# Scan states and weighted products in one ring of nine tiles, sums five steps behind, ranks in two parts

**Trace summary.** The page is one execution under the profiler, slowest core; times in us unless marked ns, Lnnn a source line. Parts: engine busy times, 40 slices in busy tenths (PEclk is TensorE's granted clock), DMA queues, the critical chain, the costliest instruction groups (busy, mean ns, idle before and its releaser), DMA issues. The chain is left out here.

```text
span 17327.5 us, 183376 instructions
## 1 busy us (share of the span) xinstructions
PE 12727.0 (73%) x51055; PEld 6038.5 (35%) x51055; DVE 14500.3 (84%) x19156; ACT 8965.1 (52%) x16380; POOL 12387.8 (71%) x10756
## 2 busy tenths in 40 slices
PE   6777777777777777777777746777777777777776
PEld 3333333333333333333333312333333333333333
DVE  5888888888888888888888755888888888889898
ACT  4555655555555555555565534444444444444443
POOL 3777777777777777777777744777777777777776
PEclk9899998999989999999999867888888888888887
DMA  2333333333433333333333335666666666666665
GB/s 55 93 96 98 96 98 98 97 94 97 102 93 93 98 99 96 96 98 98 97 98 93 92 89 139 185 187 184 184 186 185 187 189 185 185 186 185 184 188 155
DMA packets 1297935, 2234.90 MB, mean 129 GB/s; under 512 B 713341, under 2 KB 759125, under 8 KB 1284629
## 3 DMA queue, kind: packets, MB, share of 16 engines
q1 hardware_dynamic: 896022, 1090.20, 24.8%
q0 software_dynamic: 368640, 1076.24, 22.0%
q10 hardware_dynamic: 32256, 56.64, 1.1%
HBM read 1493.27 MB, written 275.76 MB: 102 GB/s over the span
## 5 line engine op out<-in xcount | busy, mean ns | idle before, releaser
L1616 POOL DMA_INDIRECT G<-corners,idx x5184 | 4962.6, 957 | 2039.5 <-issue 1546.4
L1376 POOL TENSOR_TENSOR hc<-h,crep 128x768 f32<-128x768 f32 x2304 | 4179.5, 1815 | 2327.7 <-DVE h L1153 1319.0
L1137 DVE TENSOR_TENSOR ps<-dxr,ps 128x768 f32<-128x768 f32 x2304 | 2186.5, 949 | 1163.3 <-PE ps L748 1149.1
L1153 DVE TENSOR_TENSOR_SCAN h<-decay,carry,ps 128x768 f32<-128x768 f32 x1536 | 2776.6, 1808 | 146.5 <-ACT decay L968 86.3
L759 PE MATMUL ps<-hc,sel 128*96 128x512 f32 (+1 forms) x6144 | 2562.3, 545 | 377.4 <-POOL hc L1376 221.1
L968 ACT ACTIVATE decay<-dtr,a_neg 128x768 f32<-128x768 f32 x2304 | 2117.8, 926 | 336.1 <-DVE h L1153 320.6
L748 PE MATMUL ps<-bq,pick 128*128 128x512 bf16 (+1 forms) x4608 | 1240.9, 354 | 1032.1 <-DVE h L1153 799.1
L1905 DVE TENSOR_TENSOR G<-G,ps 128x1152 f32<-128x1152 f32 (+1 forms) x1152 | 1724.8, 1497 | 0.0
L759 PEld LDWEIGHTS ps<-hc,sel 128*96 128x96 f32 x6144 | 1015.7, 181 | 1624.3 <-issue 1204.7
L1647 PE MATMUL ps<-cols_t,w_def 128*96 128x384 f32 x3456 | 1360.9, 555 | 178.5 <-ACT prow L1835 172.4
L865 PE MATMUL ps<-xcp,w_local 128*96 128x384 f32 x3456 | 1422.2, 533 | 40.7 <-POOL xcp L1350 39.2
(11 more groups left out here) (243 smaller groups left out, 23747.6 us busy)
## 6 DMA issues: line engine op xcount, KB each, us to landing
crep<-c_rows SPq DMA_DIRECT2D x3072, 96.0 KB
dtr<-rel SPq DMA_DIRECT2D x2304, 96.0 KB, 2.2
dxr<-one_e SPq DMA_DIRECT2D x2304, 96.0 KB
corners<-prow SPq DMA_DIRECT2D x1536, 72.0 KB
G<-corners,idx POOLq DMA_INDIRECT x5184
x_in<-in_x SPq DMA_DIRECT2D x32, 864.0 KB, 6.6
local_all<-local_c ACTq DMA_DIRECT2D x192, 144.0 KB, 2.0
sim<-sorted_rows SPq DMA_DIRECT2D x32, 864.0 KB, 6.3
```

The lines of the kernel that those rows point to most:

```text
L1137: dve.tensor_tensor(drive, dxr[:, q % 2, cg, :], drive, ALU.mult).then_inc(S["s_drive"], 1)
L1153: dve.tensor_tensor_scan(along(h[:, v % HR, :], k), along(decay[:, v % 3, :], k), along(wide(bank_of("step", v % STEPS), P), k), first, AL ...
L1376: pool.tensor_tensor(hc[:, v % HC, :], h[:, v % HR, :], crep[:, g % CRING, :], ALU.mult).then_inc(S["s_weighted"], 1)
L1616: pool.indirect_dma_start(M["G"][:, slot(g), k, :], None, table(r), bass.IndirectOffsetOnAxis(M["idx"][side(r)][:, t, k:k + 1], 0)).then_i ...
```

**Starting point.**

| what | value |
|---|---|
| median of three runs | 17350.16 us (17348.66 to 17357.04) |
| profiled execution, its own time | 17329.28 us |
| its span in the trace | 17327.5 us |
| TensorE / VectorE busy | 12727.0 us (73%) / 14500.3 us (84%) |
| ScalarE / GpSimd busy | 8965.1 us (52%) / 12387.8 us (71%) |
| `rank_s` copies (line 1242), one in a lap | 32, from 184.8 to 9877.4 us |
| four of them in 7990.7 to 8928.6 us | one lap in 312.6 us (937.9 / 3) |
| VectorE idle, put down to TensorE's line 748, 8000 to 9000 us | 117.8 us, 92 times |
| VectorE idle for the gather (line 1281), same stretch | 13.8 us, 3 times |
| granted TensorE clock, mean | 0.863 |

**Computes.**

```python
xn = xf / jnp.maximum(jnp.linalg.norm(xf, axis=1, keepdims=True), 1e-12)
cn = cf / jnp.maximum(jnp.linalg.norm(cf, axis=1, keepdims=True), 1e-12)
sim = jnp.einsum('bdl,bd->bl', xn, cn)
sort_idx = jnp.argsort(-sim, axis=1)
inv_idx = jnp.argsort(sort_idx, axis=1)
xseq = jnp.take_along_axis(x_conv.reshape(b, D, L), sort_idx[:, None, :], axis=2)
xs = jnp.stack([xseq, jnp.flip(xseq, -1)], axis=1)
...
def step(hst, t):
    dt_l, B_l, C_l, x_l = t
    dA = jnp.exp(dt_l[..., None] * A)
    hst = dA * hst + (dt_l * x_l)[..., None] * B_l[:, :, None, :]
    y = jnp.einsum('bkdn,bkn->bkd', hst, C_l)
    return (hst, y)
```

**Change tried.** The product is written over the state, so that one ring `h` of nine tiles replaces the rings of four and five. GpSimd no longer waits for a sum; it waits for ScalarE's copy of the last column where one is kept. The scan waits for the sum of nine steps before. Sums follow the scan by five steps, by three from step 66 of a lap on, and `take_sum` moves with them. The ranks are made in two parts: tiles 0 to 5 in step 33, tiles 6 to 17 in step 45. Six scatters are issued one by one in steps 34 to 39, the other twelve in pairs in steps 46 to 51. TensorE waits for the first part of the ranks before the counts of tile 6.

```diff
-HC = 5
-LAG = 3
-HR = 4
+LAG = 3
+LONG_LAG = 5
+LONG_UNTIL = 66
+HR = 9
...
-O_RANK = O_CMP + NT + 1
-SCATTERS = 2
+O_PARTS = ((0, 6), (6, NT))
+O_RANK = tuple(O_CMP + last + 1 for _, last in O_PARTS)
+O_SCATTER = {**{O_RANK[0] + 1 + i: (i,) for i in range(6)},
+             **{O_RANK[1] + 1 + i: (6 + 2 * i, 7 + 2 * i) for i in range(6)}}
...
+    def added_at(v):
+
+        return v + (LONG_LAG if v % STEPS < LONG_UNTIL else LAG)
...
# TensorE
-                    if v >= LAG:
-                        add(v - LAG)
+                    for w in (v - LONG_LAG, v - LAG):
+                        if w >= 0 and added_at(w) == v:
+                            add(w)
...
+                    if t == O_PARTS[1][0]:
+                        pe.wait_ge(S["o_rank"], past("o_rank") + 1)
...
# VectorE
                 if v >= HR:
-                    dve.wait_ge(S["s_weighted"], v - HR + 1)
-                    if kept_until(v - HR):
-                        dve.wait_ge(S["s_carried"], kept_until(v - HR))
+                    dve.wait_ge(S["s_added"], v - HR + 1)
...
+                if s in O_RANK:
+                    j = O_RANK.index(s)
+                    tiles = slice(*O_PARTS[j])
+                    dve.wait_ge(S["o_ranked"], past("o_ranked") + O_PARTS[j][1])
...
-                    if v >= ROUND + LAG and (v - LAG) % ROUND == 0:
-                        take_sum((v - LAG) // ROUND - 1)
+                    if v >= ROUND and added_at(v // ROUND * ROUND - 1) + 1 == v:
+                        take_sum(v // ROUND - 1)
...
# GpSimd
-                    for t in range(SCATTERS * g, SCATTERS * (g + 1)):
-                        pool.indirect_dma_start(dram["sorted"], bass.IndirectOffsetOnAxis(M["rank_o"][:, t:t + 1], 0),
-                                                rows[:, t, :], None).then_inc(S["o_scatter"], 16)
+                for t in O_SCATTER.get(s, ()):
...
+                    if t in (0, O_PARTS[1][0]):
+                        pool.wait_ge(S["o_rank"], past("o_rank") + (1 if t == 0 else 2))
...
-                    if v >= HC:
-                        pool.wait_ge(S["s_added"], v - HC + 1)
-                    pool.tensor_tensor(hc[:, v % HC, :], h[:, v % HR, :], crep[:, g % CRING, :],
+                    if kept(v):
+                        pool.wait_ge(S["s_carried"], kept_until(v))
+                    pool.tensor_tensor(h[:, v % HR, :], h[:, v % HR, :], crep[:, g % CRING, :],
                                        ALU.mult).then_inc(S["s_weighted"], 1)
```

More of the change, by code:

```diff
@@ L484, in pass_one_memory @@
         dtr=b("dtr", [P, 2, CG, SC]), dxr=b("dxr", [P, 2, CG, SC]), crep=b("crep", [P, CRING, SC]),
-        decay=b("decay", [P, 3, SC]), h=b("h", [P, HR, SC]), hc=b("hc", [P, HC, SC]), carry=b("carry", [P, 2, ROUND]))
+        decay=b("decay", [P, 3, SC]), h=b("h", [P, HR, SC]), carry=b("carry", [P, 2, ROUND]))
 def pass_one(nc, ps, S, M, Wt, dram, e_image, s_image, o_image, n_image, laps):
@@ L507, in pass_one @@
     mag, one_e, rel, rest = M["mag"], M["one_e"], M["rel"], M["rest"]
-    dtr, dxr, crep, decay, h, hc = (M[n] for n in ("dtr", "dxr", "crep", "decay", "h", "hc"))
+    dtr, dxr, crep, decay, h = (M[n] for n in ("dtr", "dxr", "crep", "decay", "h"))
     chunk = lambda c: slice(c * CH, (c + 1) * CH)
@@ L548, in pass_one @@
                           "o_sim", "o_lconv", "o_local", "o_stats"], NCH)
-    each.update(dict.fromkeys(["o_centre", "o_rowsq", "o_len", "o_root", "o_diff", "o_diffsq", "o_dist", "o_rank",
+    each.update(dict.fromkeys(["o_centre", "o_rowsq", "o_len", "o_root", "o_diff", "o_diffsq", "o_dist",
                                "e_sq", "e_var", "e_root", "e_inv", "r_kept"], 1))
@@ L554, in pass_one @@
     each.update(dict.fromkeys(["s_yturned", "s_yrows"], len(backs)))
-    each.update(o_rows=NCH + 1, n_x=16, s_rows=16, s_ystored=16 * len(backs), s_y=Q, s_dtx=R, s_relu=R, s_r1=R,
+    each.update(o_rank=len(O_PARTS), o_rows=NCH + 1, n_x=16, s_rows=16, s_ystored=16 * len(backs), s_y=Q, s_dtx=R, s_relu=R, s_r1=R,
                 o_stored=16 * NCH, o_scatter=16 * NT, e_gather=16 * NT, e_saved0=32, e_saved1=16)
@@ L758, in add_state @@
                 for a, b in pieces:
-                    m = pe.matmul(wide(BY, C)[:, a:b], Wt["sel"][:, cg, :], hc[:, v % HC, a:b],
+                    m = pe.matmul(wide(BY, C)[:, a:b], Wt["sel"][:, cg, :], h[:, v % HR, a:b],
                                   start=(v % ROUND == 0), stop=(v % ROUND == ROUND - 1))
@@ L771, in add_states @@
                         m = pe.matmul(wide(BY, C)[GS * cg:GS * (cg + 1), a:b], Wt["sel"][:, 0, 0:GS],
-                                      hc[:, (v - CG + 1 + cg) % HC, a:b], start=(ng == 0), stop=(ng == NG - 1))
+                                      h[:, (v - CG + 1 + cg) % HR, a:b], start=(ng == 0), stop=(ng == NG - 1))
                 m.then_inc(S["s_added"], CG)
@@ L789, in normalise @@
                         if O:
-                            pe.wait_ge(S["o_rank"], past("o_rank") + 1)
+                            pe.wait_ge(S["o_rank"], past("o_rank") + len(O_PARTS))
                     else:
@@ L891, in _ @@
             if Sc:
-                for v in range(STEPS * laps - LAG, STEPS * laps):
-                    add(v)
+                for v in range(STEPS * laps - LONG_LAG, STEPS * laps):
+                    if added_at(v) >= STEPS * laps:
+                        add(v)
         @block.scalar
@@ L1222, in order @@
                     dve.tensor_scalar(dist[:], apart, flag[:, CEN_TILE:], None, ALU.mult).then_inc(S["o_dist"], 1)
+                if s in O_RANK:
+                    j = O_RANK.index(s)
+                    tiles = slice(*O_PARTS[j])
+                    dve.wait_ge(S["o_ranked"], past("o_ranked") + O_PARTS[j][1])
+                    if j == 0 and lap[0]:
+                        dve.wait_ge(S["o_scatter"], past("o_scatter"))
+                    step(dve.tensor_tensor(M["rank_o"][:, tiles], ps[:, BS, tiles], M["not_after"][:, tiles],
+                                           ALU.subtract))
+                    dve.tensor_copy(M["rank_s"][:, tiles], M["rank_o"][:, tiles]).then_inc(S["o_rank"], 1)
                 t, _ = sub_chunk(s, O_CMP, 1, NT)
@@ L1236, in order @@
                                       accum_out=M["not_after"][:, t:t + 1]).then_inc(S["o_cmp"], 1)
[L1237 to L1242, removed]
             def local_conv(s):
@@ L1314, in order @@
             def order(s):
[L1315 to L1318, removed]
+                for t in O_SCATTER.get(s, ()):
+                    if t == 0:
                         pool.wait_ge(S["o_rows"], past("o_rows") + NCH)
@@ L1321, in order @@
                             pool.wait_ge(S["s_rows"], past("s_rows"))
-                    for t in range(SCATTERS * g, SCATTERS * (g + 1)):
-                        pool.indirect_dma_start(dram["sorted"], bass.IndirectOffsetOnAxis(M["rank_o"][:, t:t + 1], 0),
-                                                rows[:, t, :], None).then_inc(S["o_scatter"], 16)
+                    if t in (0, O_PARTS[1][0]):
+                        pool.wait_ge(S["o_rank"], past("o_rank") + (1 if t == 0 else 2))
+                    pool.indirect_dma_start(dram["sorted"], bass.IndirectOffsetOnAxis(M["rank_o"][:, t:t + 1], 0),
+                                            rows[:, t, :], None).then_inc(S["o_scatter"], 16)
             def ties(s):
```

**After the run.** About level: a run takes 0.15% more time than it did.

The kernel after takes 17370.06 us (median of 30 runs, 17341.5 to 17403.96) against 17345.35 us for the kernel before in the same sessions (30 runs). The ratio is 1.0015 with a 95% interval of 1.001 to 1.0021: slower by 0.15%, some 25 us. The profiled execution took 17363.46 us, its span is 17361.6 us.

A forecast was written before the change was run, and what follows sets the result against it. VectorE sets pass one's pace, 48 us a lap to win; 7.45 us plus a third of 30, less some 4, gave 13 us a lap over about 30 laps, 390 us off: 16960 us, 8 in 10 between 16740 and 17220.

The forecast's parts named there:

- What bounds pass one: Pass one: VectorE sets the pace, 263.6 of 312 us a lap busy, so 48 us a lap can be won.
- The stall behind step 56: At the scatters: VectorE's 7.45 us idle behind late GpSimd and ScalarE is gone once six scatters leave.
- Two more steps between product and sum: TensorE's sums: more room should take a third of the other 30 us a lap lost to late replications.
- The wait for the copy: GpSimd's products in 60 of 72 steps: waiting for ScalarE's last-column copy could lose 0.4 us each, 24 us a lap.
- the rival: GpSimd's new wait for ScalarE's copy: lap grows by 5 us, about 17500 us; slower by over 0.2% given 0.08.
- Less comes back elsewhere: Comparisons and gathers, where GpSimd is loaded: the moved scatters and earlier VectorE waits give back some 4 us a lap.

**Why the time went up by 0.15% and did not come down.**

**The cause.** The change has three parts, and they were put into the kernel one after another; each step is given as a share of the time before in the same session (17327.5 to 17345.4 us). The ranks in two parts, with nothing else changed, make the kernel 0.65% faster (17231.5 us). The wait of GpSimd's product for ScalarE's copy of the last column, added to that kernel alone, takes 0.32% of it back (17269.6 us); with the ring shared and the sums as before the time is the same (17278.0 us), so the ring has no other cost that can be seen. Summing five steps behind instead of three then costs another 0.47%, and that is the kernel after (17370.1 us). The main cause is the wait for the copy: with every other part of the change in place and only this wait taken away, the kernel took 17237.0 us, 0.73% less than with it. The sizes depend on the order: without the wait the later sums cost 0.13%, within the noise, and the wait costs 0.3 to 0.4% beside the old sums and 0.73% beside the new ones.

**The steps of the prediction that failed.** It forecast 13 us a lap less: 7.45 for a stall behind the scatters, 10 for the later sums, less 4 that come back elsewhere. The 10 us for the later sums were not there, and the wait for the copy stood in this sum with nothing. What is left of the sum, 7.45 less 4, is 3.45 us a lap or 104 us, and the ranks alone gave 102 us (17333.2 to 17231.5). That is near in part by luck: 5.3 us a lap were won and 2.2 lost again, so both terms were too large, and their errors cancel.

**What bounds pass one: right, but not all of it can be won.** The prediction said that VectorE sets the pace, with 48 us of idle time in a lap of 312, most of it waits for TensorE's replications. That stands, and the waits are even a little longer (1149 to 1193 us in the run). But it took a good part of them as won once the late product in front was no longer waited for. The late product was one link; behind it stood ScalarE's rows and VectorE's own `take_sum`, which reads a finished sum.

**The stall behind step 56: right in its mechanism, too large.** Before, VectorE idled 7.45 us behind the scan of step 56: the next replication stood behind ScalarE's rows, ScalarE waited for a remainder from GpSimd, and GpSimd was late with 18 scatters. The prediction took this stall for gone, since six scatters leave the stretch. With the ranks alone it was 2.45 us in the same place, and the lap was 5.3 us ahead behind the scatters. In the kernel after the stall is 5.4 us; the lap is 5.4 us ahead there as well, because a wait three steps earlier went into it.

**Two more steps between product and sum: the step that failed most.** The prediction gave them a third of the other 30 us a lap, 10 us, some 300 us in all. They brought nothing: taking them out of the kernel after made it 81 us faster (17278.0 us). Where GpSimd has more work than time, room on TensorE's side does not make the product or the remainder any earlier, it only makes TensorE wait for the next thing: 246 us of waits for products vanished in 8000 us, and 205 us came back as waits for the sum's reader and for ScalarE's rows. The lap shows two costs besides: `take_sum`, 0.93 us on VectorE, moves from step 27, where the scan starts came out equal with it and without it, to step 29, where VectorE had no room for it; and step 33 is 1.45 us longer than with sums three steps behind, 0.6 of it by a VectorE copy that is held up (below).

Why the two steps weigh more beside the wait is known by place only. They cost 3.0 us a lap with it and 0.6 without. Of the 2.4 us between, 1.5 fall in steps 27 to 33 and 0.9 in steps 39 to 45. A rival stands there untested: TensorE's granted clock over pass one was 0.897 in the kernel after and 0.892 with the ranks left as before, the two kernels that have both the wait and the later sums, against 0.909 to 0.912 in the six others. Whether the clock makes part of this loss or only goes with it stays open.

**The wait for the copy: named, but as the unlikely way.** The prediction priced it at 0.4 us in each of 60 steps, 24 us of GpSimd a lap, of which it let 5 us reach the lap. The steps that keep a column are 48, not 60 (1536 copies for 32 images). In the trace of the kernel after the copy ends 0.34 us on the mean after both the scan and GpSimd's instruction before it, 16 us a lap over the 48. What reaches the time is 55 us in all with the old sums and 127 us with the new ones, 1.8 and 4.2 us for each of the prediction's 30 laps. So the price in the rival was nearly right; the error was to give it a chance of 0.08 and to put nothing for it into the sum.

The longest wait for a copy is in step 45. The kernel after: start, duration, engine and line, idle time before.

```profile
8340.61 0.93 ACT L929 ACTIVATE one_e<-mag,ones 96x768 f32<-96x768 f32 x1 [0.80 <-DMA dxr<-one_e]
...
8341.45 0.92 ACT L979 ACTIVATE decay<-dtr,a_neg 128x768 f32<-128x768 f32 x1
...
8342.28 0.19 ACT L987 ACTIVATE carry<-h 128x1 f32<-128x1 f32 x1
...
8342.63 3.75 POOL L1388 TENSOR_TENSOR h<-h,crep 128x768 f32<-128x768 f32 x2 [5.06 <-ACT carry L987]
```

The copy takes 0.19 us, but in ScalarE's order it stands behind that step's softplus work, which itself waits for a DMA, and behind the next decay. Before, GpSimd made this product 0.1 us after the scan and idled 2.19 us; now it idles 5.06 us. Here, though, GpSimd makes it up: with the wait alone added to the ranks, the lap at step 57 is only 0.1 us later than without the wait. By step 6 it is 1.0 us later. That is where the wait bites, just ahead of the gathers, in which GpSimd has no room. Step 5 of a lap, the kernel after and then before:

```profile
8151.21 1.75 DVE L1162 TENSOR_TENSOR_SCAN h<-decay,ps 128x768 f32<-128x768 f32 x1
...
8153.09 0.41 ACT L1024 ACTIVATE rows<-ps 128x288 f32<-128x288 f32 x1 [2.49 <-PE ps L830]
...
8154.69 0.19 ACT L987 ACTIVATE carry<-h 128x1 f32<-128x1 f32 x1
...
8155.02 1.81 POOL L1388 TENSOR_TENSOR h<-h,crep 128x768 f32<-128x768 f32 x1 [2.47 <-ACT carry L987]
```
```profile
8125.02 1.75 DVE L1153 TENSOR_TENSOR_SCAN h<-decay,ps 128x768 f32<-128x768 f32 x1
...
8126.85 1.81 POOL L1376 TENSOR_TENSOR hc<-h,crep 128x768 f32<-128x768 f32 x1 [1.61 <-DVE h L1153]
```

The product begins 2.05 us after the end of its scan (8152.97), where it began 0.08 us after it (8126.77). With all else in place, taking the wait away gains 1.0 us a lap between steps 6 and 17, where VectorE waits for the gathered rows, and 1.5 us between steps 17 and 33.

**Less comes back elsewhere: too small.** The prediction took 4 us a lap for GpSimd's load among the comparisons and for the gathers. With the ranks alone 2.2 us came back, from step 39 on. In the kernel after 6.3 us came back, in the gathers (1.1), from there to step 33 (3.0) and in the steps before the ranks (2.2): more than the 5.4 us that it was ahead.

**What to carry to other kernels.**

When two buffers are joined by writing in place, list who still reads the old value: the writer inherits a wait for each of them, and its length is what stands before that read in the reader's program order, not the 0.2 us of the read. Then look where the writer can't make it up: the longest such wait here (5.06 us of idle time) cost the lap next to nothing, the shorter ones ahead of a full stretch cost it more. When an engine is late because a stretch holds more of its work than fits, moving work out of the stretch pays (0.65% here), while a longer distance to its consumer brought nothing here, since another thing that this engine makes is waited for right after. Measure the parts of a change apart: one of the three here was a clear gain, hidden under the other two, and the two cost more together than each alone.

**What the runs showed of the hardware.**

A copy of 6 integers a partition on VectorE took 1.58 us where the same instruction took 0.17 us in other laps. It ended 0.02 us after the GpSimd product that had started before it:

```profile
8279.59 1.80 POOL L1388 TENSOR_TENSOR h<-h,crep 128x768 f32<-128x768 f32 x1
8279.64 0.16 DVE L1239 TENSOR_TENSOR rank_o<-ps,not_after 128x6 int32<-128x6 f32 x1
8279.83 1.58 DVE L1241 COPY rank_s<-rank_o 128x6 int32<-128x6 int32 x1
...
8281.56 0.16 PE L858 MATMUL ps<-one,tie 128*128 128x1 bf16 x1 [1.29 <-DVE rank_s L1241]
```

This befell the copy of the first part of the ranks in 17 of 32 laps of the kernel after (mean 0.87 us), in 9 of 32 with the ranks alone (0.53 us) and in 1 of 32 with sums three steps behind in the shared ring (0.25 us). In all 17 the product had started before the copy; where it started after, the copy took 0.17 to 0.20 us. The copy in step 45 of the kernel after stayed at 0.17 us. VectorE's next scan and TensorE wait for it, so 0.6 us a lap hangs on whether the two meet. The Trainium skill, page "SBUF — State Buffer", section "Who interferes with whom", says that a VectorE copy in a two-port mode and a GpSimd instruction shut each other out for a whole instruction, and that the one that comes first has its way. The trace agrees, 1.58 against 0.17 us; in which mode this copy ran no run here shows.

TensorE's mean granted clock was 0.853 in the profiled run after and 0.851 with the ring and later sums alone, against 0.859 to 0.863 in the profiled runs of the kernel before and of the other experiments. The difference lies in pass one (0.897 and 0.892 against 0.909 to 0.912); in pass two all eight have 0.796 to 0.801. The sum's matmuls took 558 ns on the mean where they took 545. Whether that is a cause of some of the loss or comes from TensorE's longer waits no run here tells.
